# Gate and up weights of a step in one transfer, one cast and one subtraction: a two-layer LoRA block on eight cores

## The chip, the cores and the metric

The kernel runs on the 8 cores of one Trainium2 chip, one program on all of them, each with its own 8 of the 64 sequences. Nothing is passed between cores. The metric is the device time of the slowest core in microseconds.

## The reference

```
x = x + x @ W0.T + bias + (x @ A0[id].T) @ B0[id].T          # layer 0, 512 -> 512, rank 16
gate = x @ Wg.T + 0.5 * (x @ Ag[id2].T) @ Bg[id2].T          # layer 1, 512 -> 1376
up   = x @ Wu.T + 0.5 * (x @ Au[id2].T) @ Bu[id2].T
act  = silu(gate) * up
x = x + act @ Wd.T + 0.5 * (act @ Ad[id2].T) @ Bd[id2].T     # 1376 -> 512
```

All is float32; x has 64 sequences of 32 tokens with 512 features, and each sequence has its own pair of adapter numbers, id and id2, of 32 and 16 adapters.

## The kernel before

A core holds 256 tokens, with the features on the 128 partitions. Each float32 operand of a matmul is split in two parts of type fp32r: ScalarE casts it (the "hi" part, `nc.scalar.copy`), VectorE subtracts the cast from the original (the "lo" part, the helper `rest`, line 362), and TensorE adds three products, lo x hi, hi x lo and hi x hi, in one PSUM bank (`mm3`, line 524).

The feed-forward width of 1376 is padded to 11 steps j of 128 columns (J = 11). Per step there are gate weights and up weights, 128 x 512 each (s = 0 and 1), down weights of the same size, adapter rows bgu (both B matrices of the step, 128 x 256) and adapter columns ad. Raw weights of all steps have their own place in `ffn_raw`; the split parts lie in rings of three (WRING, RING), and the PSUM banks of gate and up too (GURING). So a split waits until TensorE is done with the step three back, and TensorE's gate weights of step j wait for VectorE's product h of step j - 3, which reads that bank (`gu_weights`, line 544).

Nothing is scheduled by a planner: the order of each engine is the order in which its block is written, and each waits on semaphores.

- **SP** (line 175) issues the weights of layer 0, then pieces of 256 KB of `ffn_raw`, sorted so that gate and up of step j go with the down weights of step j - 2: gate 0, up 0, gate 1, up 1, down 0, gate 2, up 2, down 1, gate 3, up 3 and so on. The third to sixth piece each wait for a gather of adapter rows (a_in 2, 4, 6 and 7).
- **GpSimd** (line 202) issues the gathers: layer 0's rows, eight gathers of `a`, the first four steps of bgu, and, once gate 3 has landed, the rest of bgu with layer 1's B_down (`b_rest`).
- **ScalarE** (line 221) casts. `wgu_split(j, s)` (line 233) casts one half of a step's gate and up weights. After the cast of x1 (the output of layer 0, line 299) come one half of step 1, the four casts of the adapter's A matrices (`agu_hi`, line 308), the other half, and so on; in the loop over j (line 328) come silu(j), a half of step j + 3, the cast of h (`h_split`), the other half, bgu of step j + 3, and ad and down weights of step j + 1.
- **VectorE** (line 358) follows with the same order of remainders, `wgu_rest(j, s)` (line 369), `agu_lo` (line 448), the adapter's products `tgu_raw` (line 462), and in the loop the product `h_raw` of silu(gate) and up (`h_product`, line 386) and the remainder of h (`h_rest`, line 393).
- **TensorE** (line 519) runs layer 0, then step 0 of gate and up, half of step 1, the adapter ranks (line 661, which wait for all four `agu_lo`), and then the steps, with the down projection two steps behind the gate and up weights.

## Time and profile before

| what | us |
|---|---|
| median of 3 runs (lowest, highest) | 91.7 (91.48, 92.03) |
| the profiled execution, its own time | 91.75 |
| its span on the slowest core (all cores: 88.8 to 90.2) | 90.2 |
| TensorE busy | 76.1 (84%) |
| weight loads, beside the matmuls | 75.1 (83%) |
| VectorE busy | 52.5 (58%) |
| ScalarE busy | 45.0 (50%) |

The span runs from the first to the last instruction of a core; the time is 1.55 us longer. Busy time is an average over the span. In the page's row of 40 slices TensorE is at nine tenths or more from slice 11 on, and below that before; the transfers are done by slice 24. Times in the timelines are microseconds from the start of the span.

### The profile page before, as it was taken

The numbers are of one execution on the slowest core, as the hardware profiler recorded it, in microseconds if no ns is written. First come the engines' busy times: TensorE is split into PE (matmuls) and PEld (weight loads), VectorE is DVE, ScalarE is ACT, GpSimd is POOL, SyncE is SP. The second block draws the span as 40 slices with busy tenths as digits, with TensorE's granted clock in tenths as the row PEclk, the third lists the DMA queues.
The fourth block names the chain that finished last, engine by engine and source line by source line (L and its number), as shares of the span: only waits on it lengthen the run. The fifth ranks groups of instructions, "written<-read, shape, count | busy, mean of one in ns | idle before, by whom it ended". The sixth has DMA issues, their size and how long they took to land.

```text
span 90.2 us, 1965 instructions; the slowest of 8 cores (88.8 to 90.2 us)
## 1 busy us (share of the span) xinstructions
PE 76.1 (84%) x600; PEld 75.1 (83%) x600; DVE 52.5 (58%) x118; ACT 45.0 (50%) x109; POOL 12.1 (13%) x16
## 2 busy tenths in 40 slices
PE   0066229996999999999999999999999999999940
PEld 0065039985999999999999999999999999999930
DVE  2133324307889189898999988968391603544240
ACT  0623507105696269757879767484571405431140
POOL 0087777800000400000000000000000000000000
PEclk9999999999999999999999999999999999999996
DMA  0959987979979999999999930000000000000024
GB/s 7 194 181 269 346 274 194 297 157 275 268 209 262 277 302 356 310 320 329 311 310 326 316 108 4 0 0 4 7 0 0 0 0 0 7 0 0 0 84 148
DMA packets 7465, 14.55 MB, mean 161 GB/s; under 512 B 1056, under 2 KB 1824, under 8 KB 7328
## 3 DMA queue, kind: packets, MB, share of 16 engines
q1 hardware_dynamic: 6048, 10.37, 39.9%
q0 software_dynamic: 832, 3.47, 12.4%
q10 hardware_dynamic: 576, 0.59, 3.0%
q8 instruction: 5, 0.08, 0.4%
q14 instruction: 4, 0.03, 0.1%
HBM read 13.91 MB, written 0.52 MB: 160 GB/s over the span
## 4 chain that ended last, share of the span: by engine, by line
PE 71%; issue 8%; DMA 6%; another core or an unknown queue 5%; DVE 3%; ACT 2%; SPq 1%; DVEq 0%; ACTq 0%
PE gu_bank L522 45%; PE out_bank L522 22%; DMA w_raw<-w_first_dram 6%; PE rank_bank L522 4%; DVE wgu_lo L362 1%; ACT x_hi L278 1%; DVE bw_lo L362 1%; ACT a0T_hi L289 1%; DVE x_raw L516 1%; DVE a0T_lo L362 1%; DVE t_lo L362 0%; SPq L182 0%; SPq L181 0%; ACT ident L287 0%
## 5 line engine op out<-in xcount | busy, mean ns | idle before, releaser
L522 PE MATMUL gu_bank<-x_parts,wgu_hi 128*128 128x256 f32 x176 | 25.3, 283 | 0.0
L522 PEld LDWEIGHTS gu_bank<-x_parts,wgu_hi 128*128 128x128 f32 x176 | 23.0, 192 | 0.0
L522 PE MATMUL out_bank<-h_parts,wd_hi 128*128 128x256 f32 x88 | 16.3, 283 | 0.0
L362 DVE TENSOR_TENSOR wgu_lo<-ffn_raw,wgu_hi 128x512 fp32r<-128x512 f32 x22 | 15.1, 688 | 0.9
L522 PE MATMUL gu_bank<-x_parts,wgu_lo 128*128 128x256 f32 x88 | 15.1, 283 | 0.0
L522 PEld LDWEIGHTS out_bank<-h_parts,wd_hi 128*128 128x128 f32 x88 | 13.7, 192 | 0.0
L239 ACT CAST wgu_hi<-ffn_raw 128x512 fp32r<-128x512 f32 x22 | 13.3, 614 | 0.0
L522 PEld LDWEIGHTS gu_bank<-x_parts,wgu_lo 128*128 128x128 f32 x88 | 12.6, 192 | 0.0
L522 PE MATMUL out_bank<-h_parts,wd_lo 128*128 128x256 f32 x44 | 12.5, 283 | 0.0
L390 DVE TENSOR_TENSOR h_raw<-gu_bank,silu_sb 128x256 f32<-128x256 f32 x11 | 4.6, 421 | 9.2 <-ACT silu_sb L262 9.2
L206 POOL DMA_INDIRECT a_raw<-a_dram,rows_sb x9 | 9.1, 1009 | 5.8 <-DVE rows_sb L407 3.7
L262 ACT ACTIVATE silu_sb<-gu_bank 128x256 f32<-128x256 f32 x11 | 4.2, 381 | 11.2 <-PE gu_bank L522 11.2
L522 PE MATMUL out_bank<-x_hi,wgu_hi 128*128 128x256 f32 x16 | 4.5, 376 | 6.2 <-ACT x_hi L278 5.4
L522 PEld LDWEIGHTS out_bank<-x_hi,wgu_hi 128*128 128x128 f32 x16 | 3.3, 258 | 6.4 <-issue 6.4
L522 PEld LDWEIGHTS out_bank<-h_parts,wd_lo 128*128 128x128 f32 x44 | 8.4, 192 | 0.0
L362 DVE TENSOR_TENSOR wd_lo<-ffn_raw,wd_hi 128x512 fp32r<-128x512 f32 x11 | 7.5, 686 | 0.5 <-ACT wd_hi L251 0.3
L268 ACT CAST h_parts<-h_raw 128x256 fp32r<-128x256 f32 x11 | 4.5, 406 | 6.0 <-DVE h_raw L390 6.0
L251 ACT CAST wd_hi<-ffn_raw 128x512 fp32r<-128x512 f32 x11 | 6.8, 616 | 0.1
L522 PE MATMUL gu_bank<-tgu_hi,bgu_lo 128*128 128x256 f32 x22 | 6.2, 283 | 0.0
L522 PE MATMUL gu_bank<-tgu_lo,bgu_hi 128*128 128x256 f32 x22 | 6.2, 283 | 0.0
L522 PE MATMUL gu_bank<-tgu_hi,bgu_hi 128*128 128x256 f32 x22 | 6.2, 283 | 0.0
L362 DVE TENSOR_TENSOR wgu_lo<-w_raw,wgu_hi 128x512 fp32r<-128x512 f32 (+1 forms) x5 | 2.8, 582 | 5.3 <-issue 4.0
(86 smaller groups left out, 118.2 us busy)
## 6 DMA issues: line engine op xcount, KB each, us to landing
ffn_raw<-ffn_dram SPq DMA_DIRECT2D x33, 256.0 KB, 11.2
w_raw<-w_dram SPq DMA_DIRECT2D x3, 256.0 KB
out_dram<-x_raw SPq DMA_DIRECT2D x2, 256.0 KB, 2.7
x_raw<-x_dram ACTq DMA_DIRECT2D x2, 128.0 KB, 2.7
w_raw<-w_first_dram SPq DMA_DIRECT2D x2, 128.0 KB, 2.8
x_raw<-x_dram ACTq DMA_DIRECT2D x1, 256.0 KB
a_raw<-a_dram,rows_sb POOLq DMA_INDIRECT x9
mask_sb<-mask_dram SPq DMA_DIRECT2D x1, 128.0 KB
```

What stands on the lines that cost most here:

```text
L206: nc.gpsimd.indirect_dma_start(dst, None, table, bass.IndirectOffsetOnAxis(rows.bitcast(U32), 0)).then_inc(arrived, 16)
L239: nc.scalar.copy(wgu_hi[j % WRING][:, s], ffn_raw[:, j, s]).then_inc(wgu_hi_ready, 1)
L251: nc.scalar.copy(wd_hi[j % RING][:], ffn_raw[:, j, 2]).then_inc(wd_hi_ready, 1)
L262: nc.scalar.activation(silu_sb[j % RING][:], gu_tile(j, 0), ACT.Silu).then_inc(silu_ready, 1)
L268: nc.scalar.copy(h_parts[j % RING][:, 0], h_raw[j % RING][:]).then_inc(h_hi_ready, 1)
L278: nc.scalar.copy(x_hi[:, own], x_raw[:, own]).then_inc(x_hi_ready, 1)
L289: nc.scalar.copy(a0T_hi[:].rearrange("p k c -> p (k c)"), a0T_bank[:]).then_inc(a0T_hi_ready, 1)
L362: return nc.vector.tensor_tensor(lo, raw, f32(hi), ALU.subtract)
L390: nc.vector.tensor_tensor(h_raw[j % RING][:], gu_tile(j, 1), silu_sb[j % RING][:], ALU.mult).then_inc(h_raw_ready, 1)
L516: nc.vector.tensor_scalar(out_sb[:, m, :], out_tile(m), bias_sb[:, m:m + 1], None, ALU.add).then_inc(out_odd_ready, 1)
L522: return nc.tensor.matmul(out, w, v, start=start, stop=stop, skip_group_check=True)
```

## The change

Gate and up weights of a step lie side by side in the input array, are moved by one transfer of 512 KB (4 KB per partition), cast by one instruction of 1024 columns, and subtracted by one of 1024. Each semaphore that counted halves now counts steps; the wait of a cast for the ring is for both halves. On both engines the merged instruction stands where the first half stood. SP's order becomes gate/up 0, 1 and 2, down 0, gate/up 3, down 1 and so on, and its waits are for a_in 3 ahead of step 1 and a_in 7 ahead of step 2. GpSimd's last gather waits for gate and up of step 3.

```diff
-            pieces.sort(key=lambda piece: piece[0] + 2 * (piece[1] == 2))
             sp.wait_ge(a0_in, 16)
-            for n, (j, s, arrived) in enumerate(pieces):
-                if n in (2, 3, 4, 5):
-                    sp.wait_ge(a_in[(2, 4, 6, 7)[n - 2]], 16)
-                sp.dma_start(ffn_raw[:, j, s], t["ffn"][j, s]).then_inc(arrived, 16)
+            for j in range(J):
+                if j in (1, 2):
+                    sp.wait_ge(a_in[4 * j - 1], 16)
+                sp.dma_start(ffn_raw[:, j, 0:2], t["gateup"][j]).then_inc(wgu_in[j], 16)
+                if j >= 2:
+                    load_wd(j - 2)
+            load_wd(J - 2)
+            load_wd(J - 1)
...
-            pool.wait_ge(gate_in[3], 16)
+            pool.wait_ge(wgu_in[3], 16)
             gather(b_raw[:, cut:], b_in[1], t["b_rest"], ids1)
...
-            def wgu_split(j, s):
-                act.wait_ge((gate_in, up_in)[s][j], 16)
+            def wgu_split(j):
+                act.wait_ge(wgu_in[j], 16)
                 if 1 <= j < WRING:
-                    act.wait_ge(w0_used, 2 * (j - 1) + s + 1)
+                    act.wait_ge(w0_used, 2 * j)
                 elif j >= WRING:
-                    act.wait_ge(wgu_used, 2 * (j - WRING) + s + 1)
-                nc.scalar.copy(wgu_hi[j % WRING][:, s], ffn_raw[:, j, s]).then_inc(wgu_hi_ready, 1)
+                    act.wait_ge(wgu_used, 2 * (j - WRING) + 2)
+                nc.scalar.copy(wgu_hi[j % WRING][:], ffn_raw[:, j, 0:2]).then_inc(wgu_hi_ready, 1)
...
-            wgu_split(1, 0)
+            wgu_split(1)
             for i in range(NSEQ):
                 act.wait_ge(a_in[i], 16)
...
-            wgu_split(1, 1)
             bgu_split(0)
-            wgu_split(2, 0)
+            wgu_split(2)
...
-            wgu_split(2, 1)
             bgu_split(1)
...
                 if 4 <= j + 3 < J:
-                    wgu_split(j + 3, 0)
+                    wgu_split(j + 3)
                 h_split(j)
-                if 4 <= j + 3 < J:
-                    wgu_split(j + 3, 1)
...
-            def wgu_rest(j, s):
-                dve.wait_ge(wgu_hi_ready, 2 * j + s + 1)
-                rest(wgu_lo[j % WRING][:, s], ffn_raw[:, j, s], wgu_hi[j % WRING][:, s]).then_inc(wgu_lo_ready, 1)
+            def wgu_rest(j):
+                dve.wait_ge(wgu_hi_ready, j + 1)
+                rest(wgu_lo[j % WRING][:], ffn_raw[:, j, 0:2], wgu_hi[j % WRING][:]).then_inc(wgu_lo_ready, 1)
...
-            wgu_rest(3, 0)
+            wgu_rest(3)
...
                 h_product(j)
                 if j == 0:
-                    wgu_rest(3, 1)
                     ad_rest(0)
                     wd_rest(0)
...
-                pe.wait_ge(wgu_hi_ready, 2 * j + s + 1)
+                pe.wait_ge(wgu_hi_ready, j + 1)
...
-                pe.wait_ge(wgu_lo_ready, 2 * j + s + 1)
+                pe.wait_ge(wgu_lo_ready, j + 1)
```

VectorE around the remainders of the adapter's A matrices (`agu_lo`), before the change; `bgu_lo` is the remainder of a step's adapter rows, `ranksum_sb` the sum that starts the adapter's products:

```order
L362 TENSOR_TENSOR wgu_lo<-ffn_raw,wgu_hi 128x512 [waits wgu_hi_ready]
L362 TENSOR_TENSOR agu_lo<-a_raw,agu_hi 128x4x4x16 [waits agu_hi_ready] x4
L362 TENSOR_TENSOR wgu_lo<-ffn_raw,wgu_hi 128x512 [waits wgu_hi_ready]
L362 TENSOR_TENSOR bgu_lo<-b_raw,bgu_hi 128x256 [waits bgu_hi_ready]
L362 TENSOR_TENSOR wgu_lo<-ffn_raw,wgu_hi 128x512 [waits wgu_hi_ready]
L455 TENSOR_TENSOR ranksum_sb<-rank_bank,ranklo_sb 128x256 [waits ranklo_ready]
```

The same place with the change:

```order
L362 TENSOR_TENSOR wgu_lo<-ffn_raw,wgu_hi 128x1024 [waits wgu_hi_ready]
L362 TENSOR_TENSOR agu_lo<-a_raw,agu_hi 128x4x4x16 [waits agu_hi_ready] x4
L362 TENSOR_TENSOR bgu_lo<-b_raw,bgu_hi 128x256 [waits bgu_hi_ready]
L362 TENSOR_TENSOR wgu_lo<-ffn_raw,wgu_hi 128x1024 [waits wgu_hi_ready]
L453 TENSOR_TENSOR ranksum_sb<-rank_bank,ranklo_sb 128x256 [waits ranklo_ready]
```

The second half of step 1 has moved from behind `agu_lo` to in front of it, and the second half of step 2 to in front of `ranksum_sb`.

VectorE around the first product `h_raw`, before the change:

```order
L362 TENSOR_TENSOR wgu_lo<-ffn_raw,wgu_hi 128x512 [waits wgu_hi_ready]
L362 TENSOR_TENSOR tgu_lo<-tgu_raw,tgu_hi 128x256 [waits tgu_hi_ready] x2
L362 TENSOR_TENSOR bgu_lo<-b_raw,bgu_hi 128x256 [waits bgu_hi_ready] x2
L362 TENSOR_TENSOR wgu_lo<-ffn_raw,wgu_hi 128x512 [waits wgu_hi_ready]
L390 TENSOR_TENSOR h_raw<-gu_bank,silu_sb 128x256 [waits silu_ready]
L362 TENSOR_TENSOR wgu_lo<-ffn_raw,wgu_hi 128x512 [waits wgu_hi_ready]
L362 TENSOR_TENSOR ad_parts<-a_raw,ad_parts 128x2x64 [waits ad_hi_ready]
L362 TENSOR_TENSOR wd_lo<-ffn_raw,wd_hi 128x512 [waits wd_hi_ready]
```

The same place with the change:

```order
L362 TENSOR_TENSOR tgu_lo<-tgu_raw,tgu_hi 128x256 [waits tgu_hi_ready] x2
L362 TENSOR_TENSOR bgu_lo<-b_raw,bgu_hi 128x256 [waits bgu_hi_ready] x2
L362 TENSOR_TENSOR wgu_lo<-ffn_raw,wgu_hi 128x1024 [waits wgu_hi_ready]
L390 TENSOR_TENSOR h_raw<-gu_bank,silu_sb 128x256 [waits silu_ready]
L362 TENSOR_TENSOR ad_parts<-a_raw,ad_parts 128x2x64 [waits ad_hi_ready]
L362 TENSOR_TENSOR wd_lo<-ffn_raw,wd_hi 128x512 [waits wd_hi_ready]
```

The second half of step 3 has moved from behind `h_raw` to in front of it.

SP's order of the weights, before the change (`ffn_raw` in pieces of 256 KB, the last row 27 of them):

```order
L195 DMA ffn_raw<-ffn_dram 128x512 [waits a0_in]
L195 DMA ffn_raw<-ffn_dram 128x512
L195 DMA ffn_raw<-ffn_dram 128x512 [waits a_in2]
L195 DMA ffn_raw<-ffn_dram 128x512 [waits a_in4]
L195 DMA ffn_raw<-ffn_dram 128x512 [waits a_in6]
L195 DMA ffn_raw<-ffn_dram 128x512 [waits a_in7]
L195 DMA ffn_raw<-ffn_dram 128x512 x27
```

And with the change:

```order
L197 DMA ffn_raw<-gateup_dram 128x1024 [waits a0_in]
L197 DMA ffn_raw<-gateup_dram 128x1024 [waits a_in3]
L197 DMA ffn_raw<-gateup_dram 128x1024 [waits a_in7]
L191 DMA ffn_raw<-down_dram 128x512
L197 DMA ffn_raw<-gateup_dram 128x1024
L191 DMA ffn_raw<-down_dram 128x512
```

The down weights of step 0 have moved from in front of step 2's gate and up weights to behind them, and so on for each step.

## Rows read from the trace of the kernel before

**Rows 1.** The view of the cores.

```profile
core 1: 90.2 us, clock 0.991
...
die 0 (median of its cores): 90.0 us, clock 0.998
die 1 (median of its cores): 88.9 us, clock 1.000
```

**Rows 2.** Chain of waits, core 1: start us, us, what.

```profile
29.14 1.80 PE rank_bank L522 x16
...
83.06 3.61 PE out_bank L522 x30
```

**Rows 3.** Groups by shape, core 1: count, busy us, mean ns, idle before.

```profile
L362 DVE TENSOR_TENSOR wgu_lo<-ffn_raw,wgu_hi 128x512 fp32r<-128x512 f32 x22 | 15.1, 688 | 0.9
...
L239 ACT CAST wgu_hi<-ffn_raw 128x512 fp32r<-128x512 f32 x22 | 13.3, 614 | 0.0
...
L362 DVE TENSOR_TENSOR h_parts<-h_raw,h_parts 128x256 fp32r<-128x256 f32 x11 | 4.7, 424 | 1.9 <-ACT h_parts L268 1.8
...
L268 ACT CAST h_parts<-h_raw 128x256 fp32r<-128x256 f32 x11 | 4.5, 406 | 6.0 <-DVE h_raw L390 6.0
```

**Rows 4.** Timeline, core 1, ScalarE: start us, us, line, instruction, count.

```profile
21.66 1.14 ACT L239 CAST wgu_hi<-ffn_raw 128x512 fp32r<-128x512 f32 x2
...
25.29 0.61 ACT L239 CAST wgu_hi<-ffn_raw 128x512 fp32r<-128x512 f32 x1
...
34.75 1.14 ACT L239 CAST wgu_hi<-ffn_raw 128x512 fp32r<-128x512 f32 x2
```

**Rows 5.** Timeline, core 1, VectorE.

```profile
21.86 0.42 DVE L362 TENSOR_TENSOR t_lo<-t_raw,t_hi 128x256 fp32r<-128x256 f32 x1
22.38 1.29 DVE L362 TENSOR_TENSOR wgu_lo<-ffn_raw,wgu_hi 128x512 fp32r<-128x512 f32 x2
23.71 0.48 DVE L438 SCALAR_TENSOR_TENSOR x_parts<-out_bank,const_sb,x_parts 128x256 fp32r<-128x256 f32 x1
...
26.00 0.69 DVE L362 TENSOR_TENSOR wgu_lo<-ffn_raw,wgu_hi 128x512 fp32r<-128x512 f32 x1
26.61 1.43 DVE L362 TENSOR_TENSOR agu_lo<-a_raw,agu_hi 128x256 fp32r<-128x256 f32 x4
...
36.60 0.42 DVE L390 TENSOR_TENSOR h_raw<-gu_bank,silu_sb 128x256 f32<-128x256 f32 x1 [0.44 <-ACT silu_sb L262]
```

**Rows 6.** Timeline, core 1, weight loads of TensorE.

```profile
22.40 0.19 PEld L522 LDWEIGHTS out_bank<-t_hi,bw_lo 128*128 128x128 f32 x1 [0.79 <-issue]
...
24.54 0.19 PEld L522 LDWEIGHTS gu_bank<-x_parts,wgu_lo 128*128 128x128 f32 x1
...
28.86 0.19 PEld L522 LDWEIGHTS rank_bank<-x_parts,agu_hi 128*128 128x128 f32 x1
...
37.17 1.03 PEld L522 LDWEIGHTS gu_bank<-x_parts,wgu_hi 128*128 128x128 f32 x8
```

**Rows 7.** Timeline, core 0, ScalarE.

```profile
42.91 0.41 ACT L245 CAST bgu_hi<-b_raw 128x256 fp32r<-128x256 f32 x1 [1.96 <-DMA b_raw<-b_rest_dram,rows_sb]
...
44.22 0.61 ACT L239 CAST wgu_hi<-ffn_raw 128x512 fp32r<-128x512 f32 x1
```

**Rows 8.** Timeline, core 0, weight loads of TensorE.

```profile
47.44 0.31 PEld L522 LDWEIGHTS rank_bank<-h_parts,ad_parts 128*128 128x128 f32 x2
```

**Rows 9.** Queues, core 1, 38 to 39 us: GpSimd's q0, SP's q1; packets, MB, share.

```profile
q0 software_dynamic: 29, 0.27, 71.0%
q1 hardware_dynamic: 29, 0.06, 22.1%
```

**Rows 10.** Timeline, core 1, SP, 16 to 20 us.

```profile
17.60 0.33 SPq L195 DMA_DIRECT2D ffn_raw<-ffn_dram  x1
```

**Rows 11.** Transfers issued 17.4 to 17.7 us, core 1: KB, us to landing.

```profile
ffn_raw<-ffn_dram SPq DMA_DIRECT2D x1, 256.0 KB, 6.3
```

**Rows 12.** Timeline, core 1, GpSimd.

```profile
30.54 0.94 POOL L206 DMA_INDIRECT b_raw<-b_rest_dram,rows_sb  x1 [12.49 <-DMA ffn_raw<-ffn_dram]
```

More of the change, by code:

```diff
@@ L143, in lora_ffn_program @@
         const_in, mask_in = sem("const_in"), sem("mask_in")
-        gate_in, up_in, wd_in = ([sem(f"{n}_in{j}") for j in range(J)] for n in ("gate", "up", "wd"))
+        wgu_in, wd_in = ([sem(f"{n}_in{j}") for j in range(J)] for n in ("wgu", "wd"))
         a0_in, b0_in = sem("a0_in"), sem("b0_in")
@@ L187, in _, with load_wd @@
             sp.dma_start(mask_sb, t["mask"]).then_inc(mask_in, 16)
-            pieces = [(j, s, arrived[j]) for j in range(J) for s, arrived in enumerate((gate_in, up_in, wd_in))]
-            pieces.sort(key=lambda piece: piece[0] + 2 * (piece[1] == 2))
+            def load_wd(j):
+                sp.dma_start(ffn_raw[:, j, 2], t["down"][j]).then_inc(wd_in[j], 16)
             sp.wait_ge(a0_in, 16)
-            for n, (j, s, arrived) in enumerate(pieces):
-                if n in (2, 3, 4, 5):
-                    sp.wait_ge(a_in[(2, 4, 6, 7)[n - 2]], 16)
-                sp.dma_start(ffn_raw[:, j, s], t["ffn"][j, s]).then_inc(arrived, 16)
+            for j in range(J):
[6 more added lines that the diff above has]
+            load_wd(J - 1)
             for tiles in OUT_CUTS:
@@ L294, in _ @@
             t_split(1)
-            wgu_split(0, 0)
-            wgu_split(0, 1)
+            wgu_split(0)
             for m in range(KT):
@@ L323, in _ @@
             wd_split(0)
-            wgu_split(3, 0)
-            wgu_split(3, 1)
+            wgu_split(3)
             for j in range(J):
@@ L433, in _ @@
             t_rest(1)
-            wgu_rest(0, 0)
-            wgu_rest(0, 1)
+            wgu_rest(0)
             for m in range(KT):
@@ L440, in _ @@
                                                ALU.subtract).then_inc(x1_lo_ready, 1)
-            wgu_rest(1, 0)
+            wgu_rest(1)
             for q in range(NQ):
@@ L449, in _ @@
                          agu_hi[part].rearrange("p k c r -> p c k r")).then_inc(agu_lo_ready, 1)
-            wgu_rest(1, 1)
             bgu_rest(0)
-            wgu_rest(2, 0)
+            wgu_rest(2)
             dve.wait_ge(ranklo_ready, 1)
@@ L465, in _ @@
                 last.then_inc(tgu_raw_ready, 1)
-            wgu_rest(2, 1)
             for s in range(2):
@@ L494, in _ @@
                 if 4 <= j + 3 < J:
-                    wgu_rest(j + 3, 0)
+                    wgu_rest(j + 3)
                 h_rest(j)
-                if 4 <= j + 3 < J:
-                    wgu_rest(j + 3, 1)
                 if j + 3 < J:
@@ L649, in _ @@
             b_rows(3, l0_done)
-            pe.wait_ge(wgu_lo_ready, 2)
+            pe.wait_ge(wgu_lo_ready, 1)
             for k in range(KT):
@@ L730 @@
         "w0": w0[1:],
-        "ffn": np.stack([gate, up, down], axis=1),
+        "gateup": np.stack([gate, up], axis=2),
+        "down": down,
         "mask": own.astype(np.float32),
```

## The prediction

> **What bounds the kernel now.** First the spans of the cores: 90.2 us on core 1, the slowest, 90.0 in the median of die 0 and 88.9 in that of die 1, all at a granted clock of 0.99 or 1.00 [rows 1]. Then the chain of waits on core 1: TensorE's adapter ranks stand in it from 29.14 us, and its last stretch of TensorE ends at 83.06 + 3.61 = 86.67 us, with nothing but matmuls between [rows 2]. From about 24.5 us on TensorE is the bound. Freeing ScalarE or VectorE of work gives nothing there; only a matmul that finds its operand late can change the end, and it moves everything behind it. So the change has to be priced by asking, for each place where TensorE arrives, how long before that the operand was ready. The timelines of the three engines answer that. Last come the transfers, for the one ScalarE instruction that waits for a transfer in the loop.
>
> **How long the merged instructions are.** The trace holds none of 1024 columns. A cast of 512 takes 0.614 us, one of 256 takes 0.406: 0.208 per 256 columns, so 0.614 + 2 x 0.208 = 1.03 us. A subtraction takes 0.688 and 0.424: 0.688 + 2 x 0.264 = 1.22 us [rows 3]. From above, two casts back to back span 1.14 us and two subtractions 1.29 [rows 4, 5]; from below, a cost with no fixed part is 4 x 0.208 = 0.83 and 4 x 0.264 = 1.06. I take the straight line, since the two shapes it starts from are the same instruction on the same memory, and keep the other two for the range. A reader of a result starts about 0.10 us after its end (cast ends 25.29 + 0.61 = 25.90, subtraction starts 26.00); on one engine the next instruction starts about 0.08 before the end of the last (26.69 and 26.61) [rows 4, 5]; a weight load of TensorE starts 0.12 after the end of what it waits for (21.86 + 0.42 = 22.28, and 22.40) [rows 5, 6].
>
> **What is removed.** Eleven casts and eleven subtractions, each pair 0.11 and 0.07 us shorter as one. Worth nothing: the work lies beside TensorE's unbroken stretch. Eleven of 33 issues of SP, worth nothing either, since SP is queued far ahead of its readers.
>
> **What is added: a half now waits for the whole.** Four places.
>
> The first subtraction of W gate/up (step 0) starts after the whole cast, 21.66 + 1.03 + 0.10 = 22.79, and ends at 24.01; the first remainder of x1 behind it on VectorE starts at 23.93 instead of 23.71 and ends at 24.41. TensorE's load is at 24.54, so it must be there by 24.42 [rows 4 to 6]. Cost 0, with nothing to spare.
>
> The adapter remainders (agu_lo) now stand behind a subtraction of both halves of step 1. Cast 25.29 to 26.32, subtraction 26.42 to 27.64, the four remainders from 27.56, and they span 1.43: end 28.99. Before it was 26.61 + 1.43 = 28.04. TensorE loads the first adapter weights at 28.86, so it needs them by 28.74: 0.70 of slack was there, 0.95 is taken. **Cost 0.25 us** [rows 4 to 6]. The bounds: with the short durations the end is 28.63 and the cost 0; with the long ones 29.17 and 0.43.
>
> The product h of step 0 now stands behind both halves of step 3 on VectorE, where before one half went in front of it and one behind. All times here shift with TensorE by what was lost before, so I reckon without that shift. Cast 34.75 to 35.78, subtraction 35.88 to 37.10, product from 37.02 to 37.44. Before, the product ran from 36.60 to 37.02, and TensorE's load of step 3, which waits for it because it writes the PSUM bank that the product reads, was at 37.17, so it needed it by 37.05: it was in time by 0.03 us [rows 4 to 6]. **Cost 0.39 us.** Bounds: product ends at 37.08 or 37.62, cost 0.03 or 0.57. In the same stretch the remainder of step 2's second half leaves the place between the adapter's products and their remainders, which shortens that chain; it had slack, so it gives nothing.
>
> In the loop the whole cast goes between silu and the cast of h, and the whole subtraction between the product and the remainder of h. This is tightest on core 0 at step 2, because there ScalarE first waits 1.96 us for the second gather of adapter rows (b_rest), until 42.91 [rows 7]. From that start to the end of the remainder of h: 1.31 to the cast of weights (44.22), 1.03, 0.10, 1.22, less 0.08, 0.42 for the remainder: 4.00 us. TensorE's load is at 47.44, needed 47.32 [rows 8], later by the 0.64 lost before: 47.96. So ScalarE must start by 43.96. Does the gather land later? GpSimd issues it once the gate weights of step 3 are there, which were the ninth piece of 256 KB in SP's order; now it waits for gate and up of step 3, and these end the ninth piece too, as the down weights moved back behind them. So its start stays. Its pace: in the 1 us window from 38 us its queue and SP's queue move 29 packets each, 71.0% and 22.1% of 16 engines, 0.39 and 0.12 us per packet [rows 9]. That is one for one. Half of SP's packets double to 4 KB, 0.06 us more on average, nine turns per engine: 0.55 us, 1.1 if all doubled. Start of ScalarE then 43.46, at most 44.0: cost 0, at most 0.05.
>
> What SP does earlier: the weights of step 1 go in one piece of 512 KB after a_in[3], instead of after a_in[2] and a_in[4]. The later half was issued at 17.60 and landed 6.3 us on, at 23.90 [rows 10, 11]; the cast wants it at 25.29. Cost 0. The down weights of step 0 become the seventh piece instead of the fifth; the ninth has landed when GpSimd issues b_rest at 30.54 [rows 12], and their cast stands just ahead of that at 34.75. Cost 0.
>
> **Sum:** 0.25 + 0.39 = 0.64 us, on every core, since all four places follow TensorE's own pace. The profiled execution took 91.75 us, which becomes 92.39; from the median, 91.7, it is 92.34. **I predict 92.4 us**, 0.7% slower. The bounds of the two durations give 0.03 to 1.00 us, 91.7 to 92.8. What a measurement can tell from no change here is about 0.5%, 0.46 us.
>
> **Rivals.**
>
> *No change.* The long instructions cost less than the straight line, or one of the two waits does not come. With only one of 0.25 and 0.39 left, the time is 91.9 to 92.1. For it: both costs are differences of a few tenths from slacks that I read to 0.05. Against it: the second place had 0.03 us of slack, so any delay of the product shows, and the subtraction cannot start before the whole cast is over. 0.22.
>
> *Not slower: the head gets shorter.* Die 0 is 1.1 us behind die 1 [rows 1], which can only arise ahead of the unbroken stretch, and on core 1 the load unit is idle for 0.79 us before 22.40 [rows 6]. If fewer and larger transfers between 12.8 and 22 us let that stretch run as on die 1, 1.1 us come back and 0.64 go: 91.3. It decides from a gain of 0.64 us on, and is told from no change only from 1.1 on. Against it: the bytes that are issued there are the same. 0.08.
>
> *The gather lands late.* If it lands more than 0.5 us later than I reckon, ScalarE starts after 43.96 on core 0 and TensorE waits for the remainder of h; 1.0 us over is 93.4. For it: the landing already differs by a microsecond and more between cores. 0.10.
>
> *The queues do not take turns by single packets.* Were it a whole transfer's share of an engine, eight rows, between two rows of the gather, then half of eight turns would carry 16.4 KB more: 65.5 KB at the 325 GB/s / 16 = 20.3 GB/s of that window, 3.2 us. ScalarE would start at 46.1, 2.15 us too late: 94.6. The 29 against 29 packets of [rows 9] speak against it. 0.03. The Trainium skill, DMA: Bandwidth & Descriptors, Queues, rings and completion order, has the rule behind this rival: an engine drains a packet of some 9 to 17 descriptors from one ring before it turns to the next. By that rule the time would be this rival's; the trace's even counts do not bear it out.
>
> **How the numbers follow.** Forecast 0.57, no change 0.22, shorter head 0.08, late gather 0.10, turns by transfer 0.03. The range is 91.8 to 93.3: below it lie most of the shorter head and the low end of no change, above it the last rival and half of the late gather, some 0.2 together. Slower by over 0.5%: the two late cases and the forecast, less the few hundredths of it that fall short of 92.16, with a little of the no-change case: 0.70. Faster: 0.05, the larger part of a shorter head only just reaching it. Same: 0.25.
>
> **What would show it.** In the profile after: casts of 1024 columns near 1.03 us and subtractions near 1.22; a gap of about 0.25 us in TensorE before the first adapter matmul and of about 0.4 before the first matmul of step 3, released by VectorE's agu_lo and h_raw; from there to the end the same unbroken stretch. b_rest issued within half a microsecond of now. I am wrong if TensorE has no gap after 25 us, if the gap is at step 2's ranks instead, or if die 0's lag behind die 1 changes by as much as the sum.

## The result and the profile after

| | before | after |
|---|---|---|
| median of all executions timed together, us | 91.83 (18 runs) | 94.78 (18 runs) |
| lowest, highest | 91.27, 99.2 | 92.15, 97.35 |
| above 93.5 us | 2 of 18 | 13 of 18 |
| ratio of undisturbed executions, 95% | | 1.0072 [1.0039, 1.0106] |

The ratio leaves out executions that lie well above the fastest. It agrees with the forecast: +0.66 us, with an interval of 0.36 to 0.97, where 0.64 was reckoned. The median of all executions, 94.78 us, does not: it lies above the forecast range of 91.8 to 93.3. The long executions are more frequent with the change, and the one that was profiled (94.78 us) shows where its time went. The result has two parts, then: a cost of 0.6 us in both profiled executions of the changed kernel, and a second one of some microseconds in a part of its executions. Run again later the same kernel had a median of 92.39 us, 4 of 12 above 93.5 (after_again below).

The cores of the profiled execution, the view that answers to [rows 1]:

```profile
core 0: 90.5 us, clock 1.000
...
core 4: 90.2 us, clock 1.000
core 5: 93.2 us, clock 0.982
...
core 7: 93.0 us, clock 0.982
die 0 (median of its cores): 90.7 us, clock 0.999
die 1 (median of its cores): 91.8 us, clock 0.991
```

Six of eight cores are at 90.2 to 91.0 us, and two of die 1 (5 and 7) are 2 us and more longer at a lower mean clock. It is not a die that is slow; it is two cores.

**The merged instructions**, from the page's costliest groups, answer to [rows 3]:

```profile
L362 DVE TENSOR_TENSOR wgu_lo<-ffn_raw,wgu_hi 128x1024 fp32r<-128x1024 f32 x11 | 13.5, 1224 | 4.3 <-ACT wgu_hi L245 4.3
...
L245 ACT CAST wgu_hi<-ffn_raw 128x1024 fp32r<-128x1024 f32 x11 | 11.4, 1038 | 1.1 <-DMA ffn_raw<-gateup_dram 1.1
```

1.04 and 1.22 us, where the straight line gave 1.03 and 1.22.

**The two places that the forecast rests on**, on core 4: weight loads of TensorE (start, us, line, instruction, count, idle before), the view of [rows 6].

```profile
28.79 0.19 PEld L516 LDWEIGHTS rank_bank<-x_parts,agu_hi 128*128 128x128 f32 x1 [0.18 <-issue]
...
37.49 1.01 PEld L516 LDWEIGHTS gu_bank<-x_parts,wgu_hi 128*128 128x128 f32 x8 [0.31 <-issue]
```

The same core's VectorE, the view of [rows 5]:

```profile
26.11 1.23 DVE L362 TENSOR_TENSOR wgu_lo<-ffn_raw,wgu_hi 128x1024 fp32r<-128x1024 f32 x1 [0.42 <-ACT wgu_hi L245]
27.25 1.42 DVE L362 TENSOR_TENSOR agu_lo<-a_raw,agu_hi 128x256 fp32r<-128x256 f32 x4
...
35.81 1.23 DVE L362 TENSOR_TENSOR wgu_lo<-ffn_raw,wgu_hi 128x1024 fp32r<-128x1024 f32 x1 [0.88 <-ACT wgu_hi L245]
36.95 0.42 DVE L390 TENSOR_TENSOR h_raw<-gu_bank,silu_sb 128x256 f32<-128x256 f32 x1
```

The four adapter remainders now stand behind a subtraction of 1.23 us, and end at 28.67; TensorE loads at 28.79, 0.12 later, after 0.18 us of idleness. The product h of step 0 stands behind another and ends at 37.37; TensorE loads at 37.49 after 0.31. All eight cores show these two gaps, 0.18 to 0.19 and 0.31 to 0.32 us. The releaser is given as "issue", so it is by the 0.12 us between VectorE's end and the load that they are told. What they cost is in the chain of waits of core 4 (start us, us, what). Before:

```profile
28.30 1.80 PE rank_bank L522 x16
30.10 10.12 PE gu_bank L522 x84
```

With the change:

```profile
28.82 2.03 PE rank_bank L516 x16
30.86 6.53 PE gu_bank L516 x54
37.38 0.14 issue
37.52 3.83 PE gu_bank L516 x30
```

The rank matmuls take 2.03 us where they took 1.80, and the 84 matmuls into the gate and up banks behind them 6.53 + 0.14 + 3.83 = 10.50 where they took 10.12: 0.23 + 0.38 = 0.61 us. (The idle time that the load unit shows is smaller than what the chain loses, as the loads run ahead of the matmuls.)

**The third place** is the one the forecast called free. ScalarE on core 0, the view of [rows 7]:

```profile
44.27 0.41 ACT L251 CAST bgu_hi<-b_raw 128x256 fp32r<-128x256 f32 x1 [3.91 <-DMA b_raw<-b_rest_dram,rows_sb]
...
45.58 1.04 ACT L245 CAST wgu_hi<-ffn_raw 128x1024 fp32r<-128x1024 f32 x1
46.62 0.41 ACT L274 CAST h_parts<-h_raw 128x256 fp32r<-128x256 f32 x1
```

The gather of b_rest was issued at 31.71 us instead of 31.24, and its reader starts at 44.27 instead of 42.91. From there the chain runs as reckoned, and TensorE's load of the ranks of step 2 comes 4.23 us later, the view of [rows 8]:

```profile
48.50 0.30 PEld L516 LDWEIGHTS rank_bank<-h_parts,ad_parts 128*128 128x128 f32 x2 [0.57 <-issue]
```

On core 5 the same wait is longer. ScalarE:

```profile
45.55 0.41 ACT L251 CAST bgu_hi<-b_raw 128x256 fp32r<-128x256 f32 x1 [6.61 <-DMA b_raw<-b_rest_dram,rows_sb]
```

Its weight loads of TensorE:

```profile
46.59 0.19 PEld L516 LDWEIGHTS gu_bank<-tgu_hi,bgu_lo 128*128 128x128 f32 x1 [0.80 <-issue]
...
49.77 0.39 PEld L516 LDWEIGHTS rank_bank<-h_parts,ad_parts 128*128 128x128 f32 x2 [2.40 <-issue]
```

Again 49.77 - 45.55 = 4.22 us from the cast to the load. Here TensorE stands still twice: 0.80 us for the remainder of step 4's adapter rows and 2.40 for the remainder of h. Core 5 was ahead: it loaded the first adapter weights at 27.21 us, core 0 at 28.64. Being ahead, it wants b_rest sooner, at 49.77 - 0.80 - 2.40 - 4.22 = 42.35 us, where core 0 wants it at 48.50 - 0.57 - 4.23 = 43.70.

The chain of waits on core 5 (start us, us, what) then shows something more:

```profile
31.95 13.46 DMA b_raw<-b_rest_dram,rows_sb
...
49.13 0.43 DVE h_parts L362
...
49.80 0.66 PE rank_bank L516 x2
50.46 2.56 PE out_bank L516 x12
53.02 3.79 PE gu_bank L516 x30
...
57.05 1.44 PE out_bank L516 x12
```

The wait for the gather is 13.46 us of that chain. And the 12 matmuls of the down projection right behind the wait take 2.56 us, later ones 1.44. Its windows (us, busy time and count for each engine, then PEclk, the granted clock, DMA share and GB/s) say why:

```profile
40.00:46.00 6.00, 6.00 (x51) 5.79 (x49) 0.19 (x1) 0.45 (x2) 0.00 (x0) 1.00 0.96 325
...
48.00:50.00 2.00, 0.20 (x1) 0.23 (x2) 2.00 (x4) 2.00 (x6) 0.00 (x0) 0.98 1.06 328
50.00:51.00 1.00, 1.00 (x6) 1.00 (x6) 1.00 (x4) 0.53 (x1) 0.00 (x0) 0.50 0.84 305
51.00:52.00 1.00, 1.00 (x7) 1.00 (x7) 1.00 (x2) 0.83 (x4) 0.00 (x0) 0.50 1.02 348
52.00:53.00 1.00, 1.00 (x6) 1.00 (x6) 1.00 (x5) 1.00 (x4) 0.00 (x0) 0.50 0.87 330
53.00:54.00 1.00, 1.00 (x9) 1.00 (x8) 1.00 (x4) 0.81 (x1) 0.00 (x0) 0.83 0.32 123
```

From 50 to 53 us the granted clock is 0.50, the lower of the two levels (1.2 GHz of 2.4), right after two waits of 0.80 and 2.40 us; before them, from 40 to 46, it was 1.00. Core 7 shows the same after its waits of 0.86 and 2.40. The sum for core 5 against its own chain of before (span 89.2, first adapter matmul at 28.68): it is ahead by 1.44 us (28.68 against the load at 27.21 with the 0.03 to the matmul), and pays 0.6 for the two early gaps, 0.80 + 2.40 for the late gather and 1.12 + 0.42 + 0.19 in what follows the wait (down projection, ranks and gate/up at 53.02, most of it the slow clock): 5.5 - 1.4 = 4.1, and the span grew by 4.0.

### The profile page after: what moved, and what is told of

It reads as the page before. It is cut to its first block, busy times and chain, and to the rows that moved or that the text cites. A ratio compares the mean times of both kernels' runs of the same rounds, so it can differ in the third digit from the quotient of the medians.

```text
span 93.2 us, 1898 instructions; the slowest of 8 cores (90.2 to 93.2 us)
## 1 busy us (share of the span) xinstructions
PE 77.7 (83%) x600; PEld 76.3 (82%) x600; DVE 50.9 (55%) x107; ACT 43.8 (47%) x98; POOL 12.0 (13%) x16
## 3 DMA queue, kind: packets, MB, share of 16 engines
q0 software_dynamic: 832, 3.47, 11.9%
## 4 chain that ended last, share of the span: by engine, by line
PE 43%; DMA 32%; POOL 9%; issue 7%; ACT 3%; DVE 1%; SPq 1%; POOLq 0%; ACTq 0%; DVEq 0%
PE gu_bank L516 24%; PE out_bank L516 17%; DMA b_raw<-b_rest_dram,rows_sb 14%; DMA ffn_raw<-gateup_dram 8%; POOL a_raw L212 8%; DMA a_raw<-a_dram,rows_sb 7%; DMA rows_sb<-rows_dram 2%; PE rank_bank L516 2%; POOL b_raw L212 1%; ACT wgu_hi L245 1%; SPq L191 1%; ACT ad_parts L262 1%; ACT wd_hi L257 1%; DVE x_raw L510 1%; DVE h_parts L362 0%
## 5 line engine op out<-in xcount | busy, mean ns | idle before, releaser
L516 PE MATMUL out_bank<-h_parts,wd_hi 128*128 128x256 f32 x88 | 17.3, 295 | 0.0
L362 DVE TENSOR_TENSOR wgu_lo<-ffn_raw,wgu_hi 128x1024 fp32r<-128x1024 f32 x11 | 13.5, 1224 | 4.3 <-ACT wgu_hi L245 4.3
L516 PEld LDWEIGHTS out_bank<-h_parts,wd_hi 128*128 128x128 f32 x88 | 14.7, 205 | 0.0
L516 PE MATMUL out_bank<-h_parts,wd_lo 128*128 128x256 f32 x44 | 13.0, 295 | 0.0
L245 ACT CAST wgu_hi<-ffn_raw 128x1024 fp32r<-128x1024 f32 x11 | 11.4, 1038 | 1.1 <-DMA ffn_raw<-gateup_dram 1.1
L516 PEld LDWEIGHTS out_bank<-h_parts,wd_lo 128*128 128x128 f32 x44 | 9.0, 205 | 0.0
L362 DVE TENSOR_TENSOR bgu_lo<-b_raw,bgu_hi 128x256 fp32r<-128x256 f32 x11 | 4.5, 419 | 5.9 <-ACT bgu_hi L251 5.9
L251 ACT CAST bgu_hi<-b_raw 128x256 fp32r<-128x256 f32 x11 | 4.4, 404 | 6.6 <-DMA b_raw<-b_rest_dram,rows_sb 6.6
```

What stands on the lines that cost most here:

```text
L245: nc.scalar.copy(wgu_hi[j % WRING][:], ffn_raw[:, j, 0:2]).then_inc(wgu_hi_ready, 1)
L251: nc.scalar.copy(bgu_hi[j % RING][:], bgu_raw[:, j]).then_inc(bgu_hi_ready, 1)
L362: return nc.vector.tensor_tensor(lo, raw, f32(hi), ALU.subtract)
L516: return nc.tensor.matmul(out, w, v, start=start, stop=stop, skip_group_check=True)
```

## The experiments

Theory, before the experiments: the two early gaps come from the merged cast and subtraction alone, and the late gather from the merged transfers (their larger rows, and the order that they impose on SP). The rivals are told in the expectations. Times below are medians of all executions. On the gather of b_rest each profile gives two numbers for each of 8 cores, its issue and the start of the cast that waits for it. The first table is of the kernels in which the gather is issued at its usual place, with the rows of SP's gate and up transfers; issue to cast is the mean over the cores where ScalarE waited for the gather.

| kernel | rows | issue, mean (range) | issue to cast | cores with a gap at step 2's ranks |
|---|---|---|---|---|
| before | 2 KB | 30.6 (28.2 to 31.8) | 11.2 | 0 |
| before_again | 2 KB | 30.4 (28.9 to 32.6) | 11.1 | 1 |
| cast_only | 2 KB | 30.4 (28.2 to 32.4) | 11.1 | 0 |
| rows_2k | 2 KB | 31.8 (30.5 to 33.2) | 11.3 | 2 |
| d0_first_2k | 2 KB | 30.7 (29.6 to 31.9) | 11.4 | 0 |
| after | 4 KB | 31.8 (30.9 to 32.6) | 12.4 | 5 |
| after_again | 4 KB | 30.3 (27.8 to 31.9) | 12.5 | 3 |
| dma_only | 4 KB | 31.2 (28.0 to 34.4) | 12.3 | 3 |
| halves_13 | 4 KB | 30.2 (28.6 to 31.4) | 11.9 | 1 |
| d0_first | 4 KB | 30.1 (28.7 to 31.2) | 12.1 | 0 |

| kernel | us, median (lowest, highest), runs | above 93.5 us | ratio to before, 95% |
|---|---|---|---|
| cast_only | 92.55 (92.29, 93.43), 6 | 0 | 1.0097 [1.0051, 1.0143] |
| dma_only | 92.21 (92.0, 95.13), 6 | 2 | 1.0040 [1.0001, 1.0080] |
| early_gather | 92.64 (92.33, 93.61), 6 | 1 | 1.0122 [1.0067, 1.0177] |
| halves_13 | 92.83 (92.06, 95.57), 6 | 2 | 1.0077 [1.0023, 1.0130] |
| rows_2k | 92.75 (92.07, 98.6), 11 | 5 | 1.0075 [1.0043, 1.0108] |
| late_gather | 97.24 (96.4, 97.96), 7 | 7 | 1.0558 [1.0493, 1.0623] |
| halves_13_early | 91.86 (91.59, 92.82), 12 | 0 | 1.0030 [1.0000, 1.0060] |
| before_early | 91.64 (91.38, 92.19), 12 | 0 | 1.0003 [0.9978, 1.0028] |
| d0_first | 92.76 (92.15, 93.49), 6 | 0 | 1.0101 [1.0033, 1.0169] |
| d0_first_2k | 92.44 (92.09, 94.74), 12 | 2 | 1.0075 [1.0043, 1.0107] |
| after_again | 92.39 (91.89, 96.57), 12 | 4 | 1.0042 [1.0007, 1.0077] |

One profile of moved gathers bears on that table too. In late_gather, with rows of 2 KB, the mean issue was at 34.9 us, and issue to cast took 12.1 us over all eight cores, as long as with rows of 4 KB. So the size of the rows is not all that sets this time.

The first four, the next four and the last three ran together; of the kernel before beside them 1 of 11, 3 of 28 and 0 of 22 executions were above 93.5 us.

### cast_only: one cast and one subtraction, transfers as before

```diff
-                act.wait_ge(wgu_in[j], 16)
+                act.wait_ge(gate_in[j], 16)
+                act.wait_ge(up_in[j], 16)
...
-            pool.wait_ge(wgu_in[3], 16)
+            pool.wait_ge(gate_in[3], 16)
```

SP's loop and the input array are those of the kernel before.

> The transfers of the kernel before (33 of 256 KB, GpSimd's last gather after gate 3), with the merged cast and subtraction. Theory A (the sum of the prediction): the same two gaps in TensorE as in the changed kernel, 0.2 us before the adapter ranks and 0.4 before step 3, so 92.3 to 92.5 us where no core waits for the gather. Theory B (the transfers made the gather late, and the wait for it is what makes most executions of the changed kernel 94 to 97 us): b_rest is issued and lands as before, bgu of step 4 is cast by 42 to 43.4 us, the spread of the times shrinks to that of the kernel before, a median near 92.4. Theory C (the longer times are a state of the chip and have nothing to do with the transfers): the median stays near 94.8, as with the change.

Core 0's weight loads show the two early gaps as in the changed kernel:

```profile
28.68 0.19 PEld L511 LDWEIGHTS rank_bank<-x_parts,agu_hi 128*128 128x128 f32 x1 [0.19 <-issue]
...
37.37 0.77 PEld L511 LDWEIGHTS gu_bank<-x_parts,wgu_hi 128*128 128x128 f32 x6 [0.31 <-issue]
```

And its ScalarE has b_rest early, with no gap at the ranks of step 2 on any core:

```profile
41.73 0.41 ACT L246 CAST bgu_hi<-b_raw 128x256 fp32r<-128x256 f32 x1 [1.33 <-DMA b_raw<-b_rest_dram,rows_sb]
```

So the merged instructions alone bring the two gaps. On cores 4 to 7 one or both are larger (up to 0.81 us), but these cores end before core 3, which sets the time. The ratio, 1.010, is 0.9 us, and the 0.6 us of the gaps lies inside its interval. The merged instructions do not delay the gather.

### dma_only: one transfer, cast and subtracted in halves

```diff
-            def wgu_split(j):
+            def wgu_split(j, s):
...
-            def wgu_rest(j):
+            def wgu_rest(j, s):
```

SP's loop and the gather's wait are those of the changed kernel, and ScalarE's and VectorE's order that of before.

> The merged transfers and their waits, with casts and subtractions in halves at their old places. Theory A: the gaps of 0.2 and 0.4 us are gone, TensorE's stretch from step 0 to the ranks of step 2 is that of the kernel before. Theory B: the gather lands 1 to 2 us later than before (44 to 45.5), but the chain from it to the remainder of h is 3.3 us instead of 4.0, so a core waits only where the cast of bgu starts after about 44.0: the gap is 0.7 us shorter than in the changed kernel and still there on the latest cores; median between 92 and 94. Theory C: median 94.8 whatever is merged.

The two early gaps are gone, and the late gather is there, in the profiled execution (93.61 us) on three cores. Core 7, ScalarE:

```profile
44.71 0.41 ACT L251 CAST bgu_hi<-b_raw 128x256 fp32r<-128x256 f32 x1 [5.18 <-DMA b_raw<-b_rest_dram,rows_sb]
```

Core 7, weight loads:

```profile
45.76 0.19 PEld L528 LDWEIGHTS gu_bank<-tgu_hi,bgu_lo 128*128 128x128 f32 x1 [0.40 <-issue]
...
48.20 0.30 PEld L528 LDWEIGHTS rank_bank<-h_parts,ad_parts 128*128 128x128 f32 x2 [1.68 <-issue]
```

With the halves the chain from the cast to the load is 48.20 - 44.71 = 3.49 us; with the merged cast it was 4.22. So the two halves of the change meet here: the transfers make b_rest late, and the merged cast and subtraction take 0.73 us of what slack there was.

### early_gather: the changed kernel, its last gather issued a step sooner

```diff
-            pool.wait_ge(wgu_in[3], 16)
+            pool.wait_ge(wgu_in[2], 16)
```

> The changed kernel with GpSimd's last gather issued after gate and up of step 2 instead of step 3, some 2.5 us earlier. Theory A: 92.3 to 92.5 us, the gaps of 0.2 and 0.4 stay. Theory B: no TensorE gap at the ranks of step 2 on any core, no granted clock of 0.98 on a single core, and the times lie within 0.5 us of each other; median 92.4. A rival of B, that the gather takes its share from the weights of steps 3 and 4 and these come late: a wait of the cast of step 3 or 4 for its transfer. Theory C: median 94.8.

Issue at 25.8 to 28.7 us; the early gaps stay (0.18 to 0.20 and 0.31 to 0.32 us) and none is left at the ranks of step 2 on any core. The two early gaps are what is left, and their 0.7% lies just inside the ratio's interval, whose middle is 1.2%. Two signs that theory B named did not come: the times are spread over 1.3 us and not 0.5, and cores 0 and 5 have a mean clock of 0.981 and 0.978. On core 0 the clock read 0.50 from 14 to 16 us, long before the gather, so a late gather is not the only thing after which it is low.

### halves_13: steps 1 and 3 in halves again

```diff
-            wgu_split(1)
+            wgu_split(1, slice(0, 1))
...
+            wgu_split(1, slice(1, 2))
             bgu_split(0)
...
-            wgu_rest(3)
+            wgu_rest(3, slice(0, 1))
...
                 if j == 0:
+                    wgu_rest(3, slice(1, 2))
                     ad_rest(0)
```

> The changed kernel with steps 1 and 3 cast and subtracted in halves at their old places, all transfers and all other steps merged. Theory A: both gaps of TensorE before step 3's ranks are gone (0.2 and 0.4 us). Theory B: TensorE comes to the ranks of step 2 0.6 us earlier than with the change and waits that much longer for the gather on the cores where it is late, so those executions do not get faster: median near 94.8, and only the executions without a late gather go to 91.7 to 91.9. Against B: a median near 91.8.

Neither of the early gaps is left, so each comes of that step's second half. The late gather stays (bgu of step 4 cast at 42.99 us on core 5, with 0.22 us of idleness at the ranks), and with it executions up to 95.57. The expectation had the executions without a late gather at 91.7 to 91.9 us and the median near 94.8; the lowest was 92.06 and the median 92.83. The ratio, 1.008, is no lower than that of the changed kernel, so this run shows the gaps gone but not the time come back; the next one does.

### halves_13_early: both repairs

The edits of halves_13 and of early_gather.

> The changed kernel with steps 1 and 3 in halves and the gather issued after step 2's gate and up. Both causes are taken away: no gap of TensorE from step 0 on. Median equal to the kernel before where that has no late gather, 91.6 to 91.9 us, and no execution above 92.5. If the merged transfers also cost in the head, 0.2 to 0.4 more, as dma_only's 1.004 may say.

No early gap, none at the ranks, no execution above 93.5 of 12 (one, at 92.82, is above the 92.5 that was expected as the most), and 1.003 [1.000, 1.006]. Against early_gather, which differs from it only in the halves of steps 1 and 3, the median is 0.78 us lower (91.86 and 92.64): with the gather out of the way, the time of the two gaps comes back. With both places mended the merged transfers and the nine other merged instructions cost next to nothing, and give nothing.

### before_early: the kernel before, its gather sooner

```diff
-            pool.wait_ge(gate_in[3], 16)
+            pool.wait_ge(gate_in[2], 16)
```

> The kernel before with its last gather issued after gate of step 2 instead of step 3. Its typical execution had 0.5 to 1 us of slack at the gather, so the median stays, 91.8 (ratio 0.997 to 1.002); its rare long executions go if they come from the gather and stay if they do not. Against it: the gather takes turns with the weights of steps 2 and 3, and these come late, 0.2 to 0.5 us slower.

1.0003 [0.998, 1.003]: in the kernel before this wait was not what set the end. Its executions stay within 91.38 to 92.19, where 3 of 28 of the unaltered kernel beside it were above 93.5; 12 executions are too few to show that its long ones came of the gather.

### late_gather: the kernel before, its gather later

```diff
-            pool.wait_ge(gate_in[3], 16)
+            pool.wait_ge(up_in[4], 16)
```

> The kernel before, only with GpSimd's last gather issued after up of step 4 instead of gate of step 3, four pieces or some 4 us later. Theory B (a late gather alone makes the long times, with TensorE's clock falling after the wait): bgu of step 4 is cast at 45 to 47 us on every core, TensorE waits 1 to 3 us at the ranks of step 2, and runs after it at 1.2 GHz for a while on those cores; 94 to 98 us in every execution. Theory C: 92 us.

Issue at 34.4 to 36 us, the cast of bgu of step 4 at 45.6 to 47.9, and on every core TensorE waits at the ranks of step 2 (0.98 to 1.68 us), on seven also ahead of them, for the remainder of step 4's adapter rows (up to 2.84 us). All executions are at 96.4 us or more: the delay of one gather, and nothing else, makes the kernel before as long as the longest of the changed one. Windows of core 7, columns as above:

```profile
52.00:53.00 1.00, 1.00 (x7) 1.00 (x6) 1.00 (x4) 0.80 (x3) 0.00 (x0) 0.50 0.55 213
...
55.00:56.00 1.00, 1.00 (x6) 1.00 (x6) 1.00 (x4) 1.00 (x3) 0.00 (x0) 0.50 0.00 0
56.00:57.00 1.00, 1.00 (x10) 1.00 (x9) 1.00 (x3) 0.41 (x2) 0.00 (x0) 0.90 0.00 0
```

Behind its waits of 2.39 and 1.56 us the clock is at its lower level until 56 us and nearly full in the next. The wait and the slow stretch come together on five of the eight cores; on cores 0, 1 and 6 the clock stays at 1.00.

### rows_2k: the merged transfer in rows of 2 KB

```diff
-                sp.dma_start(ffn_raw[:, j, 0:2], t["gateup"][j]).then_inc(wgu_in[j], 16)
+                sp.dma_start(ffn_raw[:, j, 0:2], t["gateup"][j].rearrange("s p h -> p s h")).then_inc(wgu_in[j], 16)
...
-        "gateup": np.stack([gate, up], axis=2),
+        "gateup": np.stack([gate, up], axis=1),
```

> The changed kernel, its 11 merged transfers and their order and waits kept, but with gate and up apart in the input, so that each transfer moves 256 rows of 2 KB instead of 128 of 4 KB. Theory B1 (the gather is late because its queue takes turns row by row with SP's, and SP's rows are twice as long): from its issue to the cast of bgu of step 4 it takes 11.0 us as with the 33 transfers, not 12.1 as with rows of 4 KB, and long times are as rare as in cast_only: median 92.5. Theory B2 (it is late because of the order and the waits of the merged transfers, so that it is issued later): 2 KB rows change nothing, issue at 31 us and later, median 94 to 95.

Issue to cast falls from 12.4 to 11.3 us, the time of the kernel before. The issue stays at 31.8, and long executions stay (5 of 11), where theory B1 had them rare. By this run the size of the rows explains one microsecond of the lateness and something else the other; the order of SP's pieces was the candidate.

### d0_first, d0_first_2k and after_again: is it the order?

In the kernel before four pieces of SP stood between its last wait (a_in 7) and the piece that triggers the gather; with the change it is a piece more. The two kernels send down 0 ahead of that wait:

```diff
-                if j in (1, 2):
-                    sp.wait_ge(a_in[4 * j - 1], 16)
+                if j == 1:
+                    sp.wait_ge(a_in[3], 16)
+                if j == 2:
+                    sp.wait_ge(a_in[6], 16)
+                    load_wd(0)
+                    sp.wait_ge(a_in[7], 16)
...
-                if j >= 2:
+                if j >= 3:
                     load_wd(j - 2)
```

> Here SP sends the down weights of step 0 between gate/up 1 and gate/up 2, once ScalarE is through row 6 of that group, and only then waits for row 7: so four pieces of weights (gate/up 2, down 1, gate/up 3, down 2 or their like) no longer become five behind that wait. Theory A (the b_rest gather goes out late because one more piece of weights stands between SP's last wait and the gather's trigger, and lands later still because it is of a kernel with 4 KB rows beside it): issue about 1 us earlier than in the changed kernel (mean 30.8 us against 31.8), issue to cast of step 4 still about 12, cast at 42.5 to 43.5, waits at the ranks of step 2 on two cores or fewer; the two gaps of 0.2 and 0.3 us in TensorE's loads remain. Time 92.3 to 92.6 us, fewer than a third of executions above 93.5. Theory B (the late issue is that of bigger transfers, whose issue or whose row size alone delays everything): issue stays at 31.8 and the long executions are as frequent as in the changed kernel beside it.

> As d0_first, and the merged transfer is cut into 256 rows of 2 KB. Theory A: issue at 30.8, issue to cast about 11.1 us, so the cast of step 4 at about 41.9 and no wait at the ranks of step 2: what is left of the change is the two gaps of 0.2 and 0.3 us, 92.3 to 92.5 us, executions above 93.5 as rare as in the kernel before (about one in ten). Theory B: as the changed kernel, long executions frequent.

> The changed kernel unaltered, beside the two others on the same chip, for how often its executions are long. Both theories: undisturbed ratio near 1.007, median of all runs above 93.5; issue of the b_rest gather 31 to 32.6 on most cores.

The issue comes at 30.1 us in d0_first and 30.7 in d0_first_2k. But it comes at 30.3 in the unaltered kernel beside them too. The order gains 0.3 us at best, not the one microsecond that theory A wanted, and 31.8 is not a property of the changed kernel. A is refuted as far as the order goes; B, that the issue stays at 31.8, is as well. For after_again itself a median above 93.5 was expected, and it was 92.39. What held in all three is the other number: 12.1 and 12.5 us from issue to cast with 4 KB rows, 11.4 with 2 KB. Long executions were 0 of 6, 2 of 12 and 4 of 12, too few to tell the three apart.

### before_again: a second look at the kernel before, unaltered

> The kernel before, unaltered, for a second profiled execution. Theory A (the start of the b_rest gather differs from execution to execution by more than the change of order moves it; only the time from its issue to the cast is a property of the kernel): mean issue anywhere from 30 to 31.8 us, issue to cast 11.1 to 11.4. Theory B (the order of the pieces sets the start, and the changed kernel's 31.8 is a microsecond of lateness that it added): mean issue again within 0.3 us of 30.6. Time 91.6 to 91.9.

The mean issue is 30.4 us, which meets both theories: A asked for 30 to 31.8, B for 30.6 within 0.3. So this run does not decide between them. What speaks against B is after_again, where the changed order gave 30.3. From core to core the issue runs here from 28.9 to 32.6 us. On core 7 GpSimd issues late:

```profile
32.64 1.16 POOL L206 DMA_INDIRECT b_raw<-b_rest_dram,rows_sb  x1 [14.61 <-DMA ffn_raw<-ffn_dram]
```

ScalarE waits as in the changed kernel:

```profile
44.63 0.41 ACT L245 CAST bgu_hi<-b_raw 128x256 fp32r<-128x256 f32 x1 [4.42 <-DMA b_raw<-b_rest_dram,rows_sb]
```

And TensorE waits at the ranks of step 2, in the kernel before:

```profile
48.13 0.30 PEld L522 LDWEIGHTS rank_bank<-h_parts,ad_parts 128*128 128x128 f32 x2 [1.37 <-issue]
```

48.13 - 44.63 = 3.50 us again. This experiment ran on another chip than the others. Both copies of the kernel before took 92.9 to 94.7 us on it (medians 94.22 and 94.24, ratio 1.006 [0.994, 1.018]), so the expected time of 91.6 to 91.9 was missed. In the profiled one six cores have a mean clock of 0.963 to 0.976. Core 0, a window with TensorE busy throughout:

```profile
32.00:36.00 4.00, 4.00 (x32) 4.00 (x32) 3.70 (x10) 3.12 (x8) 0.97 (x1) 0.81 1.01 329
```

The clock read 0.81 there from 30 to 45 us, and TensorE had no wait from 24 us on. A long execution can also have that cause, and not only the gather.

Taken over the first table: the five profiles with 4 KB rows have a mean issue of 30.7 us, the five with 2 KB rows 30.8. The start does not differ. Issue to cast differs by 1.0 us (12.2 against 11.2), with no overlap of the means, though single cores do overlap (10.6 to 12.3 us with 2 KB, 11.3 to 13.9 with 4 KB). Cores with a gap: 12 of 40 against 3 of 40.

## Where the prediction was right, and which step of it missed

The ratio and the two places that were priced came out as forecast. That the ratio agrees to 0.02 us is partly luck: its interval is 0.6 us wide, and the same two gaps came with 1.004 in after_again, 1.010 in cast_only and 1.012 in early_gather. The firm agreement is that of the gaps.

- **Durations.** Forecast 1.03 and 1.22 us, measured 1.038 and 1.224. A straight line through two shapes of the same instruction was enough.
- **First place, remainder of x1.** Forecast free with nothing to spare; core 4 has no idle time before 28.79 in this stretch. Right.
- **Second place, agu_lo.** Forecast 0.25, measured 0.23 on core 4. cast_only shows it without the transfers, halves_13 takes it away.
- **Third place, h of step 0.** Forecast 0.39, measured 0.38, shown and removed by the same runs.
- **Fourth place, the loop.** Forecast 0, at most 0.05. **This is the step that missed.** The chain from cast to load was priced to 0.1 us (4.00 + 0.12 against 4.22 to 4.23 us, and 3.3 + 0.12 against 3.49 with halves). What failed was the landing. "0.55 us, 1.1 if all doubled" came to 1.0 us, near the upper bound, at which the text still had a cost of no more than 0.05. "So its start stays" took one core of one execution for a constant: the start runs over 4 us between cores (28.2 to 32.6 us in the two profiles of before). And "tightest on core 0" was read from that execution alone; a core that is ahead, as core 5 here, wants the gather 1.4 us sooner. On core 0 the reckoned landing left 0.50 us to spare; issue to cast then took 12.56 us against 11.67 (+0.89 for 0.55), and the issue came 0.47 later, so the start moved by 1.36 and TensorE waited.
- **The rival of the late gather** (0.10, 93.4 us) is what the profiled execution shows, and its mark was named: "if the gap is at step 2's ranks". It came in addition to the forecast, not in its place. Its size missed too: the rival had a microsecond, core 5 lost 3.2 us in waits and 1.7 in what follows them, most of it by the clock, for which the prediction had no term.
- **Queues.** The rival in which the queues turn by whole transfers is out. In the changed kernel, core 5, 38 to 39 us, the view and the window of [rows 9]:

```profile
q0 software_dynamic: 24, 0.22, 78.4%
q1 hardware_dynamic: 24, 0.08, 30.2%
```

24 packets against 24, and 17 of SP's are rows of 4 KB. Even counts would also come of bursts of equal length in both queues, which the prediction did not weigh. The order of the packets rules that out: on this core the end of 78 gather rows falls together, within 0.01 us, with the start of just one other row, and 74 times that is a row of SP's queue, 4 times another of the gather. The turns are row for row. The Trainium skill, DMA: Bandwidth & Descriptors, Queues, rings and completion order, has an engine drain a whole packet, typically some 9 to 17 descriptors, from one ring before it switches. The trace does not agree with that for this pair of queues. The lateness came to 1 us, where the prediction's rival had 3.2. That the row is the unit also fits what rows_2k shows: same bytes, same queue, half the row, one microsecond less for the other queue.
- **Shorter head.** Die 0 and die 1 differ by 1.1 us as before, the other way round because of cores 5 and 7. There is no sign of a gain in the ratio, and none in the head: TensorE loads the first adapter weights at 28.41 and 28.35 us (mean of the cores) in the two profiles of the kernel before, and at 28.57 and 28.35 in those of the changed kernel, the first gap included.
- **Its own signs of being wrong.** It named three. One came in part, a gap at step 2's ranks, beside the forecast gaps and not instead of them; one came in full, a change of die 0's lag by more than the sum (from 1.1 us behind to 1.1 ahead), which is the late gather of cores 5 and 7 again and not the head.

Open: how often a core starts its gather late, and why (between the cores of one execution of the first table the issue differs by 1.7 to 6.4 us). The number of long executions is 13 of 18 in one run and 4 of 12 in another for the same kernel. Over all runs it is 28 of 71 with merged transfers and the gather at its place, 1 of 18 with merged transfers and the gather a step sooner, and 6 of 79 for the kernel before beside them, so most of the added ones go with the time of the gather. But only two long executions of kernels with the gather as it was have a profile with the wait in it, 94.78 us of the changed kernel and 93.61 of dma_only; in the second, core 0 is nearly as long as the slowest core (91.5 and 92.0 us) without any wait for the gather, at a clock of 0.50 from 21 to 27 us. That the gather can make long executions is shown by late_gather; that it made each of the 13 is not.

## What to carry to other kernels

Before merging two instructions, list what stood between them on each engine and how much slack its reader had: the two readers with 0.70 and 0.03 us of slack cost what the longer instruction overdrew, the nine other merged pairs nothing that these runs can tell. Merging transfers can make rows longer, and queues that take turns row for row, as these two did, then serve the neighbour at a slower pace: look at what the other queue carries and who waits for it. And read a slack on all cores and, if there are two profiles, in both; where it is smaller than their spread, the cost is a chance of a wait, and a ratio that leaves the long executions out will not show it.

## What the runs showed of the hardware

- **A wait can cost more than itself.** After waits of 0.80 and 2.40 us on core 5 (0.86 and 2.40 on core 7) the granted clock read 0.50 for some 3 us, and on core 5 12 matmuls took 2.56 us instead of 1.44. A wait of 1.92 us, core 7 of after_again, its weight loads:

```profile
49.39 0.30 PEld L516 LDWEIGHTS rank_bank<-h_parts,ad_parts 128*128 128x128 f32 x2 [1.92 <-issue]
```

and its window behind that:

```profile
50.00:51.00 1.00, 1.00 (x11) 1.00 (x10) 1.00 (x3) 0.37 (x2) 0.00 (x0) 1.00 1.01 389
```

left the clock at 1.00, and so did 0.57 on core 0. The length of the waits does not settle it: in late_gather the clock fell to 0.50 on core 3 after waits of 0.91 and 1.68 us, and stayed at 1.00 on core 6 after 1.23 and 1.68. Nor is every low stretch behind such a wait: core 2 of the changed kernel has its only low stretch (two of 40 slices at 0.6) between 13.7 and 18.2 us, before the first gap.
- **Row for row.** A software queue of gathered rows (9 KB each) and a hardware queue of weights took turns one for one, beside rows of 2 KB and of 4 KB, and the longer rows of the one slowed the other: 11.2 us from issue to cast beside 2 KB rows, 12.2 beside 4 KB, and 11.3 against 12.4 in the pair rows_2k and after, which differ in the rows alone. A gather issued 4 us later took 12.1 beside 2 KB rows (late_gather), so more than the row acts on it.
- **A start is not a constant.** The same gather, behind the same weights, was issued 1.7 to 6.4 us apart on the cores of one execution.
